# A four-layer gated decoder: tokens in two halves, experts resident in SBUF, one half's seams between the other half's products

**Profiler page.** How to read it: one execution, slowest core, us unless ns; L and a number is a source line. 1 busy time by engine, 2 the same in 40 slices (tenths; PEclk the granted TensorE clock), 3 DMA queues, 4 the chain that set the end, 5 groups by cost and what they waited for, 6 DMA issues and landing times.

```text
span 3252.5 us, 58489 instructions
## 1 busy us (share of the span) xinstructions
PE 3088.8 (95%) x18462; PEld 1158.7 (36%) x18462; DVE 372.5 (11%) x1016; ACT 2564.7 (79%) x2979; POOL 201.4 (6%) x715
## 2 busy tenths in 40 slices
PE   6799999999989899999999998969899999999988
PEld 3422222222233522322323225736522222222256
DVE  3500000000022500000000004242300000000021
ACT  3499999999933389999999993322399999999932
POOL 2000000000000000000000000200000000000000
PEclk9999999999979989999999998989899999999989
DMA  6801111111130001111111112111011111111110
GB/s 188 226 33 37 36 37 37 37 37 37 37 95 0 14 31 37 39 37 38 38 37 39 37 37 69 31 36 39 12 36 37 36 37 36 37 37 37 33 29 29
DMA packets 147713, 145.72 MB, mean 45 GB/s; under 512 B 17704, under 2 KB 101149, under 8 KB 147629
## 3 DMA queue, kind: packets, MB, share of 16 engines
q1 hardware_dynamic: 141744, 142.57, 14.3%
q10 hardware_dynamic: 5884, 2.08, 0.3%
HBM read 115.21 MB, written 29.57 MB: 45 GB/s over the span
## 4 chain that ended last, share of the span: by engine, by line
PE 92%; DVE 4%; issue 1%; ACT 1%; SPq 1%; DMA 1%; POOL 1%; DVEq 0%; ACTq 0%; POOLq 0%
PE PS L1657 38%; PE PS L1676 32%; PE PS L635 5%; PE PS L619 5%; PE PS L621 2%; PE PS L861 2%; PE PS L847 1%; PE PS L1590 1%; SPq L1086 1%; PE PS L1524 1%; PE PS L1719 0%; PE PS L1718 0%; PE PS L1514 0%; PE PS L848 0%; PE PS L896 0%
## 5 line engine op out<-in xcount | busy, mean ns | idle before, releaser
L1454 ACT ACTIVATE probs<-PS 128x1024 f32<-128x1024 f32 (+1 forms) x2496 | 2275.1, 1469 | 31.3 <-PE PS L1676 27.7
L1657 PE MATMUL PS<-probs,vr 128*32 128x512 f32 (+1 forms) x9984 | 1328.4, 604 | 1.9 <-DVE accs L1881 1.9
L1676 PE MATMUL PS<-qs,kr 35*128 35x512 f32 (+1 forms) x4992 | 1122.3, 495 | 17.0 <-issue 15.4
L1676 PEld LDWEIGHTS PS<-qs,kr 35*128 35x128 f32 x4992 | 464.0, 185 | 1316.8 <-ACT probs L1454 1227.4
L1294 POOL COPY vr<-vs 128x72 f32 (+1 forms) x624 | 157.7, 253 | 2741.1 <-PE PS L1657 2395.0
L1657 PEld LDWEIGHTS PS<-probs,vr 128*32 128x32 f32 x9984 | 197.4, 108 | 315.9 <-issue 176.8
L1881 DVE COPY accs<-PS 128x512 f32<-128x512 f32 x12 | 8.3, 692 | 1510.9 <-PE PS L1643 1510.9
L662 ACT ACTIVATE probs<-PS 128x512 f32<-128x512 f32 x96 | 57.4, 598 | 129.9 <-PE PS L619 70.9
L662 ACT ACTIVATE accs<-PS 128x512 f32<-128x512 f32 x96 | 57.4, 598 | 120.5 <-PE PS L619 63.1
L619 PE MATMUL PS<-xT,wide 128*128 128x512 f32 x256 | 124.4, 604 | 0.7 <-ACT xT L347 0.7
L1879 DVE TENSOR_TENSOR PS<-PS,stair 128x256 f32<-128x256 f32 x64 | 25.4, 430 | 778.6 <-PE PS L1676 778.6
(11 more groups left out here) (275 smaller groups left out, 1209.0 us busy)
## 6 DMA issues: line engine op xcount, KB each, us to landing
kr<-key_pieces SPq DMA_DIRECT2D x1248, 64.0 KB
key_pieces<-kparts SPq DMA_DIRECT2D x36, 288.0 KB, 4.7
kr<-mask_strips SPq DMA_DIRECT2D x624, 4.0 KB
key_pieces<-probs SPq DMA_DIRECT2D x32, 288.0 KB, 4.8
vs<-values SPq DMA_DIRECT2D x2, 3672.0 KB, 15.0
values<-v_next SPq DMA_DIRECT2D x9, 432.0 KB, 5.2
wide<-in_L_ffn_w SPq DMA_DIRECT2D x28, 128.0 KB, 2.1
values<-probs SPq DMA_DIRECT2D x8, 432.0 KB, 5.4
```

The costliest lines, as they stand in the source:

```text
L1454: sc.activation(prob[n % RING][:, :, q0:], PS[:, bank:bank + 2, q0:], ACT.Exp, scale=SCALE).then_inc(p_ready, 1)
L1657: last = te.matmul(PS[32 * j:32 * j + 32, 7, q0:], vr[s.buf(c)][:, at_v:at_v + 32], prob[(n + j // 2) % RING][:, j % 2, q0:], start=fresh, ...
L1676: last = te.matmul(o, kr[b][own, p, :], qs[own, T8 // 2 * s.hh + p, 512 * s.qh + q0:512 * s.qh + 512], start=True, stop=True)
```

**Starting point.**

- median of 3 runs: 3255.33 us (3253.87 to 3255.8)
- profiled execution: 3254.26 us, its span 3252.5 us
- TensorE (matmul) busy: 3088.8 us, 95%
- ScalarE busy: 2564.7 us, 79%
- VectorE busy: 372.5 us, 11%
- mean granted TensorE clock: 0.968
- exponentials of the sweeps: 2496, 2275.1 us busy, 31.3 us idle ahead of them
- a small VectorE step (128 x 8): 0.17 to 0.20 us

**Computes.**

```
x += tanh(g0) * cross_attention_16_heads(norm(x), ctx)                # attention 0
x += tanh(.)  * tree_feed_forward(norm(x))  (q, k, v nets, softmax)
x += tanh(.)  * attention_16_heads(norm(x), ctx + x, causal in x)     # attention 1
x += tanh(.)  * 14 routed (top 2) + 2 shared experts, 128 -> 256 -> 128, silu of rms-normed input
x += tanh(.)  * layer_norm(linear attention over ctx + norm(x))       # "L2"
x += tanh(.)  * sum of 8 experts, silu(h Wg) * (h Wu), 128 -> 512 -> 128
x += tanh(.)  * cross_attention_16_heads(norm(x), ctx)                # attention 2
x += tanh(.)  * 8 routed (top 2, capacity 64) experts, gelu, 128 -> 512 -> 128
```

**Change tried.**

- Sweeps of an attention take the query half outside, the heads inside: the first 512 tokens are done after two sweeps.
- In the third sweep, which TensorE now runs unrolled, one step is put after each three chunks: the first half's attention end, layer norm, (rms norm,) router and gates. ScalarE's loop is split at round 10 to take the router's exponential. VectorE does the copies out of PSUM.
- The weights of the experts are loaded into slots that stay: the first of them during the third sweep, the rest as buffers come free. Each expert block goes through all experts for the first half, then for the second. Expert loops are unrolled.
- The other half's steps (attention end, norms, router, L2, queries of the next attention) are called between the products as `seam(half, expert)`.
- 1/sqrt is worked out on VectorE in integer and float steps, not with ScalarE's Sqrt. Layer norms go by halves.
- The output is stored in two halves.

```diff
-    for _hh in range(2):
-        for _qh in range(2):
+    for _qh in range(2):
+        for _hh in range(2):
...
+        def rsqrt(chain, dst, src, tmp):
 
             v = nc.vector
-            for n in range(NT):
+            chain(v.tensor_scalar(tmp.bitcast(I32), src.bitcast(I32), 1, None, ALU.logical_shift_right))
+            chain(v.tensor_scalar(dst.bitcast(I32), tmp.bitcast(I32), -1.0, float(ROOT_GUESS), ALU.mult, ALU.add))
+            for _ in range(3):
+                chain(v.scalar_tensor_tensor(tmp, dst, -0.5, dst, ALU.mult, ALU.mult))
+                chain(v.tensor_tensor(tmp, tmp, src, ALU.mult))
+                chain(v.scalar_tensor_tensor(dst, tmp, 1.5, dst, ALU.add, ALU.mult))
...
+            chain(v.tensor_scalar(ln_ve[:, half(h)], ln_mv[:, half(h), 1], LN_EPS, None, ALU.add))
+            rsqrt(chain, ln_rs[:, half(h)], ln_ve[:, half(h)], ln_sd[:, half(h)])
+            for n in range(NH * h, NH * h + NH):
+                last = v.tensor_scalar(dst[:, n, :], src[:, n, :], ln_mv[:, n, 0:1], ln_rs[:, n:n + 1], ALU.subtract, ALU.mult)
+            return last
...
+        def heads_pe(pe, a, h, pair, bank):
+
+            if pair == 0:
+                pe.wait_ge(acc_ev, NSW * a + 2 * h + 2)
+            elif h == 0:
+                pe.wait_ge(at_rd, NT * a + 2)
+            for j in range(2):
+                n = NH * h + 2 * pair + j
+                for hh in range(2):
+                    last = nc.tensor.transpose(PS[:, bank, 2 * P * j + P * hh:2 * P * j + P * hh + P], accs[:, hh, n * P:(n + 1) * P], ident[:, :])
+            last.then_inc(at_ps, 1)
...
+        def project_pe(pe, a, h, bank):
+
+            if h:
+                pe.wait_ge(atT_ready, a + 1)
+            else:
+                pe.wait_ge(early_ev, EARLY_AT[a] + 1)
+            te = nc.tensor
+            te.matmul(PS[:, bank, :], ones_row[0:1, :], bo[0:1, a, :].unsqueeze(1).to_broadcast([1, NH, D]), start=True, stop=False, skip_group_check=True)
+            for j in range(NH):
+                last = te.matmul(PS[:, bank, j * P:j * P + P], att_T[:, (NH * h + j) * P:(NH * h + j + 1) * P], wo[:, a, :], start=False, stop=True, skip_group_check=True)
+            last.then_inc(y_ps, 1)
...
+            def up(r):
+                h, e = divmod(r, m.n)
+                if e == 0:
+                    ready(h)
+                x_e = expert_of(i, h, e)
+                if h == 0 and i == 1:
+                    pe.wait_ge(e2_in[x_e], 16 * 3)
+                if h == 0 and i == 0 and e % 8 == 0:
+                    pe.wait_ge(e1_in[e // 8], E1_IN[e // 8])
+                    pe.wait_ge(e_scaled, e // 8 + 1)
+                if h == 0 and i == 2 and e % 4 == 0:
+                    pe.wait_ge(e3_in[e // 4], 16 * E3)
+                for c in range(m.chunks):
+                    u = r * m.chunks + c
+                    if u >= m.ring:
+                        pe.wait_ge(done, base + u - m.ring + 1)
+                    b = bank_of(m, r, c)
+                    last = te.matmul(PS[:, b, :], up_of(i, x_e, c), hT[:, cols(h)], start=True, stop=True)
+                    if m.up:
+                        last = te.matmul(PS[:, 2 + b, :], swiglu_at(x_e, 1)[:, P * c:P * c + P], hT[:, cols(h)], start=True, stop=True)
+                    last.then_inc(h_ps, 1)
...
+            up(0)
+            up(1)
+            for r in range(m.steps):
+                seam(*divmod(r, m.n))
+                down(r)
+                if r + 2 < m.steps:
+                    up(r + 2)
...
+        def early_dve(dve, chain, a):
+
+            heads_dve(dve, chain, a, 0, 0, 6)
+            heads_dve(dve, chain, a, 0, 1, 6)
+            turn_early_dve(dve, a)
+            project_dve(dve, chain, a, 0, 6)
+            ln_dve(chain, (1, 3, 7)[a], 0)
+            ln_early_dve(dve, a, (1, 3, 7)[a])
+            if a == 1:
+                rms_dve(dve, chain, 0)
+                dve.wait_ge(ht_ps, 1)
+                nc.vector.tensor_copy(h_T[:, cols(0)], PS[:, 6, :]).then_inc(early_ev, 1)
+                router_dve(dve, chain, E1, 0, 0, 6)
+                gates1_dve(dve, chain, 0)
+            if a == 2:
+                router_dve(dve, chain, E3, 1, 0, 6)
+                places_dve(dve, chain, 0)
+                gates3_dve(dve, chain, 0, 6)
...
+        def early_pe(pe, a, i):
+
+            if i == 1:
+                heads_pe(pe, a, 0, 0, 6)
+            if i == 2:
+                heads_pe(pe, a, 0, 1, 6)
+            if i == 3:
+                turn_pe(pe, a, 0, 6)
+            if i == 4:
+                project_pe(pe, a, 0, 6)
+            if i == 5:
+                ln_pe(pe, (1, 3, 7)[a], 0, 6)
+            if i == 6 and a == 1:
+                rms_pe(pe, 0, 6)
+            if i == 7 and a:
+                pe.wait_ge(early_ev, EARLY_AT[a] + (3 if a == 1 else 2))
+                router_pe(pe, rw1 if a == 1 else rw3, E1 if a == 1 else E3, 0, 6)
+            if i == 12 and a == 2:
+                places_pe(pe, 0, 6)
+            if i == 14:
+                if a == 0:
+                    pe.wait_ge(early_ev, EARLY_AT[a] + 2)
+                if a == 1:
+                    pe.wait_ge(r_cen, 1)
+                if a == 2:
+                    pe.wait_ge(r_done, 1)
...
+        def seam1_pe(pe, h, e):
+
+            if h == 0:
+                if e == 0:
+                    heads_pe(pe, 1, 1, 0, 6)
+                    heads_pe(pe, 1, 1, 1, 7)
+                if e == 1:
+                    turn_pe(pe, 1, 1, 6)
+                if e == 2:
+                    project_pe(pe, 1, 1, 7)
+                if e == 4:
+                    ln_pe(pe, 3, 1, 6)
+                if e == 6:
+                    rms_pe(pe, 1, 7)
+                if e == 7:
+                    pe.wait_ge(ln_xT, LN_COPIED[3, 1])
+                    router_pe(pe, rw1, E1, 1, 6)
+            else:
+                l2_pe(pe, 0, e, 7)
...
+        def seam1_dve(dve, chain, h, e):
+
+            if h == 0:
+                if e == 0:
+                    heads_dve(dve, chain, 1, 1, 0, 6)
+                    heads_dve(dve, chain, 1, 1, 1, 7)
+                if e == 2:
+                    project_dve(dve, chain, 1, 1, 7)
+                if e == 3:
+                    ln_dve(chain, 3, 1)
+                if e == 4:
+                    scale_dve(dve, 1)
+                if e == 5:
+                    rms_dve(dve, chain, 1)
+                if e == 7:
+                    router_dve(dve, chain, E1, 0, 1, 6)
+                if e == 9:
+                    gates1_dve(dve, chain, 1)
+            else:
+                l2_dve(dve, chain, 0, e)
...
+        def l2_dve(dve, chain, h, e):
+
+            if e == 0:
+                dve.wait_ge(dn_ev, MOE[0].n * (h + 1))
+                add_half(chain, 5, moe_acc[:, cols(h)], h)
+                ln_dve(chain, 4, h)
+            if e == 3:
+                l2_sum_dve(dve, chain, h)
+            if e == 4:
+                l2_add_dve(chain, h)
+            if e == 5:
+                ln_dve(chain, 5, h)
...
+                    if a and s.w % NSW == 2:
+                        for c in range(TC, ROUNDS_S * TC):
+                            sp.wait_ge(s_ready, s.groups + 4 * (c - TC) + 4)
+                            load_keys(s.buf(c), c, s.hh, kr_in[s.buf(c)])
+                            if c == 2 * TC:
+                                sp.wait_ge(left_ready, s.w)
+                            if 2 * TC <= c < 2 * TC + 9 and a == 1:
+                                silu_experts(sp, 0, c - 2 * TC)
+                            if 2 * TC <= c < 2 * TC + E3 and a == 2:
+                                gelu_experts(sp, 0, c - 2 * TC)
...
+                    with act.Fori(1, EXP_ROUND) as i:
+                        for c in range(TC):
+                            for p in range(4):
+                                exps(c, p, i)
+                    if s.w % NSW == 2 and a:
+                        router_act(act, (0, E1, E3)[a], a - 1, 0)
+                    with act.Fori(EXP_ROUND, ROUNDS_S) as i:
...
+                    if s.w % NSW == 2:
+                        for i in range(1, ROUNDS_S):
+                            for c in range(TC):
+                                for g in range(2):
+                                    scores(i * TC + c, g)
+                                    values(s, i * TC + c - 1, g)
+                            early_pe(pe, a, i)
...
+                    ln_act(act, 6, 1, 6)
+                    query_act(act, 1, 7)
+                    for u in range(0, T8, 2):
+                        spread_act(act, 1, u, u % 4)
```

More of the change, by code:

```diff
@@ L313, in norm_stats, with norm @@
+        def norm(chain, src, dst, h):
+            v = nc.vector
+            for n in range(NH * h, NH * h + NH):
                 last = v.bn_stats(ln_st[:, n, :], src[:, n, :])
             chain(last)
-            for n in range(NT):
+            for n in range(NH * h, NH * h + NH):
                 last = v.bn_aggr(ln_mv[:, n, :], ln_st[:, n, :])
```

(177 more changed lines are left out.)

763 lines of the change are left out of this document (449 added, 314 removed).

**Predicted.** ScalarE was taken to pace the sweeps, chains of small steps with TensorE idle or slow-clocked the rest. Terms -87 - 10 - 6 + 4 - 7 + 15 + 3.5 + 6 give about -81 us: 3174 us, range 3150 to 3200.

**After the run.** Faster: a run takes 2.1% less time than it did.

The changed kernel takes 3184.76 us (median of 4 runs, 3179.99 to 3188.49) against 3255.57 us: 70.8 us less, ratio 0.9785, 95% interval 0.9773 to 0.9798. The profiled execution took 3188.49 us, its span 3186.8 us.

What follows compares the result with a forecast made beforehand.

Steps and rivals of the forecast that it cites:

- The sweeps have room for the first half's chain: Third sweeps: ScalarE sets the pace, so short early steps cost little; short bursts and split loops add 6 us.
- Three stretches at an idle or slow TensorE shrink by about 87 us: After second and third attention and ahead of second expert block: of 109 us, 22 stay between expert products, 87 saved.
- expert blocks by 7: Expert blocks start warm and end without waiting for the last activation: 7 us saved.
- the query steps: Query work moved out of the query stretch: 4 us given back inside the expert block.
- 15 us of waits of TensorE for VectorE: All seams: with steps of 3.5 us in the first expert block, TensorE waits there for VectorE, 15 us in all.
- The root on VectorE: Each half's root: eleven chained steps, about 0.2 us each, replace 0.45 us; third layer norm, two serial halves, costs 3.5.
- The first attention's end: 37 us window after the first attention keeps half of its chain: 10 us saved.
- the query stretch: 33 us stretch keeps the second half's norm, eight of sixteen spreads and the branch: 6 us saved.
- The way to the other side: Unrolled third sweeps fed too slowly or TensorE without slack: 175 us added, near 3350 us; chance of slower 0.05.

**Why the prediction was right, and which of its terms were wrong.**

The forecast was 3174 us with a range of 3150 to 3200; the measured time is 3184.76 us, 70.8 us saved instead of 81. The stretches named below are those of the two profiled executions, which differ by 66 us.

**The main cause.** The gain is overlap: the small steps of one half of the tokens run behind work of another kind. With the first half's steps taken out of the third sweeps and done after the fourth, the kernel took 3240.65 us, 55.9 us more than the change. With the other half's steps done in one piece instead of between expert products, it took 3272.3 us, 87.5 us more. With both undone it took 3334.65 us, 77.8 us slower than the kernel before. So resident weights, unrolled loops, the order by halves and the root on VectorE together lose without the overlap; whether one of them gains a little alone no run shows. Two half chains in a row are much longer than one whole chain (after attention 2 a bare half took 25 us, all tokens 35), because steps of 0.17 us and the waits between engines do not get shorter with half the tokens.

**"The sweeps have room for the first half's chain": right, but from a row that was misread.** That ScalarE sets the pace of a sweep was read rightly: it was busy 199.28 us of 200. That TensorE's full records are stretched by waiting was taken from products near a sweep's end, 0.44 + 0.57 us where steady ones show 0.84 + 0.99. Those late products are not the same products unpressed but narrower ones, at the causal end of attention 1. The timeline of the kernel before, a steady stretch and that end:

```profile
1947.11 1.06 PE L1657 MATMUL PS<-probs,vr 128*32 128x512 f32 x8
1948.11 0.91 PE L1676 MATMUL PS<-qs,kr 35*128 35x512 f32 x4
...
1955.99 0.51 PE L1676 MATMUL PS<-qs,kr 35*128 35x128 f32 x4
1956.43 0.64 PE L1657 MATMUL PS<-probs,vr 128*32 128x256 f32 x8
```

At equal width there is slack, but far less of it. In the kernel after, right behind an early step, four scores and eight value products follow each other in 1.66 us instead of 1.83:

```profile
569.58 0.91 PE L2114 MATMUL PS<-qs,kr 35*128 35x512 f32 x4
...
571.42 0.90 PE L2114 MATMUL PS<-qs,kr 35*128 35x512 f32 x4
...
573.25 0.66 PE L386 MATMUL PS<-ident,accs 128*128 128x128 f32 x4
573.84 0.73 PE L2114 MATMUL PS<-qs,kr 35*128 35x512 f32 x4
...
575.50 0.73 PE L2114 MATMUL PS<-qs,kr 35*128 35x512 f32 x4
```

That was enough for such short steps. The third sweeps of the three attentions took 186.6, 212.2 and 187.4 us, and with the early steps moved behind the fourth sweep 184.8, 210.1 and 184.8: 6.5 us together, where 6 were forecast. The conclusion held because ScalarE does set the pace; that the misread row did not matter was luck. The Trainium skill has something near it in general: "Trainium Kernel Development and Optimization", section Performance Expectations, calls matmul busy time a bad measure of how near a kernel is to its limit, because matmuls are pipelined. This trace agrees: 199.78 us busy of 200, yet room for the early steps.

The rest of the sweeps' growth (14 us in all) is not in the third sweeps but mostly in the first ones, which do the same work before and after. The first sweep of attention 0 took 194.8 us at a granted clock of 0.95, in the kernel before 191.1 us at 0.97; with the mask moved it took 191.2 us at 0.97, with the shorter root 194.7 us at 0.95. Before and after, as windows:

```profile
169.90:361.00 191.10, 190.59 (x1216) 55.40 (x1216) 0.00 (x0) 188.01 (x205) 12.67 (x50) 0.97 0.11 36
```

```profile
175.95:370.70 194.75, 194.24 (x1216) 55.98 (x1216) 0.00 (x0) 188.31 (x205) 12.66 (x50) 0.95 0.10 35
```

So this part goes with the clock that an execution was granted there, not with the edits. Why the clock differs stays open.

**"Three stretches at an idle or slow TensorE shrink by about 87 us, expert blocks by 7, less the waits and the query steps": right.** The stretches with their expert blocks went from 156 to 141, 202 to 176 and 161 to 122 us, 80 together; by the prediction's terms it should have been 75 (87 and 7, less 15 for waits and 4 for the query steps). In the last stretch about half is idle time gone (23 to 5 us) and half is shorter busy time (138.04 to 118.04 us), as the granted clock went from 0.89 to 1.00. Of TensorE's two levels, 1.2 and 2.4 GHz, the first no longer shows there once it is not kept waiting.

**15 us of waits of TensorE for VectorE: the size right by luck, the reason mostly wrong.** The prediction put them down to the longer root of each half norm. TensorE waited 17.3 us for VectorE in the three expert blocks, 16.3 of them in the first, and 13.0 were one wait: GpSimd multiplied the values by the mask for 12.46 us, and VectorE's normalisation, begun at the same moment, stood still until that was done. With this multiplication moved behind the tenth expert's addition the kernel took 3167.41 us, 17.4 us less, and the waits in the first block fell to 4.8 us. That remainder was the root's: with six of its eleven steps left out as well, the waits in the blocks fell to 0.5 us. Before the change the same multiplication lasted as long and hurt nobody, for VectorE then only added products out of PSUM; the change put norms and two-input steps beside it. The Trainium skill has the rule, in "SBUF — State Buffer", section Who interferes with whom: VectorE and GpSimd share a second pair of SBUF ports, held exclusively for a whole instruction, and an operation of VectorE with at most one SBUF input outside the two-port modes does not take it. The trace agrees where it can be read: additions with one operand in PSUM kept 1.12 us for four while the mask ran beside them, and multiplications of two SBUF tiles stood still beside it for 7.27 to 12.42 us. A normalising step, stretched from 0.34 to 12.54 us, has one SBUF tile as input; by that rule it must have run in a two-port mode, which no view here shows.

**The root on VectorE: too cheap at the start and in the third norm.** The prediction gave 3.5 us to the third norm and nothing to the start. The stretch of the third norm grew by 7 us and the start by 6. The chain of waits of the kernel after shows the steps, with nothing beside them:

```profile
1117.35 0.18 DVE ln_ve L345
...
1117.55 0.18 DVE ln_sd L329
...
1117.76 0.18 DVE ln_rs L330
...
1119.54 0.17 DVE ln_rs L334
...
1119.73 1.11 DVE xn L348 x4
```

From 1117.55 to 1119.71 us eleven steps on a 128 x 4 tile, and again for the second half. From the first of these rows to the last it is 2.4 us for each half, 4.8 together, where the kernel before took 0.7 for all tokens: 4.1 of the 7 us. The other steps of the two halves, one after the other, add 1.4 us, and from the transposes to the scores the stretch grew by 1.6. With six of the eleven steps left out, on top of the later mask, the kernel took 3155.21 us: 12.2 us less than 3167.41. The third norm gave 2.4 us of that; between the end of attention 1's sweeps and the first scores of attention 2 the profiled executions differ by 8.8 us, where the waits in the expert blocks fell by 5.3 and the bare queries took 1.9 less. So the chain costs where nothing covers it, and also between products, as the prediction said.

**The first attention's end: 10 us forecast, 9 found; the query stretch: 6 forecast, 3 found.** At the end of attention 0 the second half has nothing to hide behind, and its chain of half the tokens takes 17 us where that of all took 26. In the query stretch TensorE still waits 5.8 us for the second half's norm.

**The way to the other side.** That the unrolled third sweeps would be fed too slowly did not happen: unrolled, but without the early steps, the third sweep of attention 0 took 184.83 us, before 184.85.

What stays open: with the mask moved the first expert block became 13.7 us shorter and the kernel 17.4. The remaining 3.7 us lie elsewhere and are no more than what the granted clock did to one first sweep between executions (191.2 and 194.8 us).

**What to carry to other kernels.**

Halving the tokens makes the serial part longer; it pays only as far as each half's small steps find products or exponentials to run beside, so count both chains bare first (here 56 and 88 us were lost when one or the other was laid bare) and then what covers them. Before a short record is read as the unpressed pace of a long one, compare the shapes of both. When work is moved beside a stage, list what every engine does there, not only the one that sets the pace: a GpSimd operation that had been harmless before the change cost some 14 us as soon as another kind of VectorE step stood next to it. And a replacement by many tiny steps is paid where nothing covers it, and between products too where these are short.

**What was not expected of the hardware.**

A VectorE operation that takes 0.34 us took 12.54 us because it began together with a 12.46 us operation of GpSimd. It shows as one very long instruction of VectorE that ends with GpSimd's, and not as a wait. In the runs with other timing the same GpSimd operation caught other VectorE steps, each of two SBUF tiles: a multiplication of 128 x 56 took 7.27 us with the first half's chain after the fourth sweep and 8.52 us with the other half's steps in one piece, and one of 128 x 4 took 12.42 us with both, where 0.22 and 0.16 us are usual. A reduction and a reciprocal with one SBUF input, and steps with an operand in PSUM, passed beside it at their usual length. The first of these runs, GpSimd and VectorE:

```profile
2004.66 12.52 POOL L652 TENSOR_TENSOR vs<-vs,mask_T 128x7344 f32<-128x7344 f32 x1 [28.86 <-DMA vs<-values]
```

```profile
2008.99 0.22 DVE L802 TENSOR_TENSOR accs<-PS,rmax 128x56 f32<-128x56 f32 x1
2009.52 0.21 DVE L814 TENSOR_REDUCE rsum<-accs 128x4 f32<-128x56 f32 x1 [0.32 <-ACT accs L795]
2009.77 0.18 DVE L815 RECIPROCAL rsum<-rsum 128x4 f32<-128x4 f32 x1
2009.98 7.27 DVE L816 TENSOR_TENSOR accs<-accs,rsum 128x56 f32<-128x56 f32 x1
2017.29 0.21 DVE L818 TENSOR_REDUCE rmax<-accs 128x4 f32<-128x56 f32 x1
```
